# Mixture-of-experts tiles: straight full-width code on ScalarE and VectorE, the choice of width on PE alone

### Which function is being tuned?

```python
EXPERT_SIZES = [(4, 256), (4, 512)]
...
topw, sel = jax.lax.top_k(probs, TOP_K)
topw = topw / (topw.sum(-1, keepdims=True) + 1e-20)
onehot = sel[:, :, None] == jnp.arange(E)[None, None, :]
combine = jnp.sum(topw[:, :, None] * onehot, axis=1)
W1e, W2e = _stack_experts(w1, w2)          # padded to 512 with zeros
h = jnp.einsum('td,edw->tew', xf, W1e)
h = jnp.square(jax.nn.relu(h))
y = jnp.einsum('tew,ewd->ted', h, W2e)
out = jnp.einsum('ted,te->td', y, combine)
```

### Which lines change?

ScalarE and VectorE no longer read the table and choose. They run one straight list of 72 steps, all at width 512. PE chooses as before. In a narrow tile ScalarE and VectorE therefore work on 512 columns, of which PE writes and reads the first 256.

```diff
--- before.py
+++ after.py
@@ -1480,7 +1480,7 @@
                 need(act, added[u % RING], adds_before(turn, u) * 16)
                 nc.scalar.activation(y[:, u % RING], bank[6 + u % 2][:, 0:DIM], ACT.Copy).then_inc(y_ready, 1)
 
-            def step(words, turn, u, width):
+            def step(turn, u, width):
                 j = turn * SLOTS + u
                 take_relu(j, u, width)
                 x_high(j + AHEAD, u)
@@ -1493,8 +1493,8 @@
             x_high(0, 0)
             x_high(1, 1)
             w2_high(3)
-            act.wait_ge(table.ready, 1)
-            all_turns(act, step)
+            for j in range(TILES):
+                step(j // SLOTS, j % SLOTS, MAXW)
             act_high(TILES - 1, 1, MAXW)
             take_y(TILES // SLOTS - 1, SLOTS - 2)
             take_y(TILES // SLOTS - 1, SLOTS - 1)
@@ -1542,8 +1542,8 @@
             x_low(0, 0)
             x_low(1, 1)
             w2_low(3)
-            dve.wait_ge(table.ready, 1)
-            all_turns(dve, step)
+            for j in range(TILES):
+                step(j // SLOTS, j % SLOTS, MAXW)
             act_low(TILES - 1, 1, MAXW)
 
         @block.tensor
```

### Where does the old version spend its time?

How to read it: one execution, slowest core, us unless ns; L and a number is a source line. 1 busy time by engine, 2 the same in 40 slices (tenths; PEclk the granted TensorE clock), 3 DMA queues, 4 the chain that set the end, 5 groups by cost and what they waited for, 6 DMA issues and landing times. The chain is left out here.

```text
span 759.5 us, 16392 instructions
## 1 busy us (share of the span) xinstructions
PE 623.3 (82%) x4934; PEld 537.6 (71%) x4934; DVE 469.4 (62%) x1218; ACT 306.9 (40%) x666; POOL 337.4 (44%) x312
## 2 busy tenths in 40 slices
PE   0269487899999999999999998521999999898882
PEld 0169465787787877878878786410899999898872
DVE  0147467677977879787797876472645454455541
ACT  3124024435354253532535334303455454455541
POOL 6734134131461815518164271733254444466574
PEclk9999879999999999999999999955999999999997
DMA  7470488001110201102011010323254545466674
GB/s 235 130 206 3 83 228 292 3 8 49 58 56 9 80 27 56 55 14 89 9 56 55 21 63 1 129 102 90 51 87 72 86 77 81 79 103 108 102 117 47
DMA packets 38624, 61.11 MB, mean 80 GB/s; under 512 B 6282, under 2 KB 31890, under 8 KB 37906
## 3 DMA queue, kind: packets, MB, share of 16 engines
q1 hardware_dynamic: 23266, 36.80, 16.9%
q0 software_dynamic: 14976, 22.10, 15.8%
q10 hardware_dynamic: 288, 1.05, 0.4%
HBM read 30.54 MB, written 28.34 MB: 78 GB/s over the span
## 5 line engine op out<-in xcount | busy, mean ns | idle before, releaser
L1445 POOL DMA_INDIRECT out<-y,token_at x72 | 114.0, 1584 | 110.7 <-SPq L1425 109.5
L702 POOL DMA_INDIRECT queue_d<-row,slot x64 | 64.1, 1002 | 163.9 <-DVE slot L1014 146.8
L1524 DVE SCALAR_TENSOR_TENSOR act_w<-relu,queue_rows 128x512 f32<-128x512 f32 (+1 forms) x72 | 45.1, 627 | 101.1 <-ACT relu L1469 51.7
L1178 PE MATMUL bank<-xt_hi,w_first 128*128 128x512 f32 x256 | 94.2, 414 | 0.9 <-DVE second_half L892 0.9
L1178 PE MATMUL bank<-w_first,xt_hi 128*128 128x512 f32 x256 | 84.3, 411 | 2.4 <-DVE xt_lo L882 1.5
L694 POOL TENSOR_TENSOR second_half<-second_half,q_inv 128x512 f32<-128x512 f32 x64 | 64.9, 1040 | 43.1 <-DVE q_inv L901 43.0
L752 ACT ACTIVATE second_half<-second_half 128x512 f32<-128x512 f32 x64 | 40.3, 632 | 88.5 <-DVE second_half L892 88.2
L760 ACT ACTIVATE k_exps<-bank,k_negmax 128x512 f32<-128x512 f32 x64 | 44.2, 690 | 75.2 <-DVE k_negmax L908 75.1
L1566 PE MATMUL bank<-w_hi,a_hi 128*128 x220 | 68.1, 310 | 1.2 <-DVE a_lo L1530 1.1
L1566 PE MATMUL bank<-w_lo,a_hi 128*128 x220 | 61.8, 281 | 0.0
L1566 PE MATMUL bank<-w_hi,a_lo 128*128 x220 | 61.6, 280 | 0.0
(11 more groups left out here) (174 smaller groups left out, 1555.9 us busy)
## 6 DMA issues: line engine op xcount, KB each, us to landing
queue_rows<-queue_d SPq DMA_DIRECT2D x74, 129.0 KB, 3.0
store<-in_L_ffn_w SPq DMA_DIRECT2D x4, 1536.0 KB, 9.2
out<-res SPq DMA_DIRECT2D x8, 512.0 KB, 2.9
h_d<-store SPq DMA_DIRECT2D x7, 512.0 KB, 8.9
h_in<-h_d SPq DMA_DIRECT2D x7, 512.0 KB, 3.8
wqk<-in_L_attn_w_qkv SPq DMA_DIRECT2D x1, 2048.0 KB, 8.0
queue_d<-filler SPq DMA_DIRECT2D x1, 1290.0 KB, 11.9
out<-y,token_at POOLq DMA_INDIRECT x72, 3.9
```

The source lines that it names most:

```text
L702: pool.indirect_dma_start(out=queue_d, in_=row[:, t, c, :], in_offset=None, out_offset=bass.IndirectOffsetOnAxis(ap=slot[:, TT * c + t:TT ...
L1178: last = nc.tensor.matmul(o, a, c, start=(n == 1), stop=(n == 3 * len(pairs)))
L1445: pool.indirect_dma_start(out=out, in_=y[:, j % RING, :], in_offset=None, compute_op=ALU.add, out_offset=bass.IndirectOffsetOnAxis(ap=toke ...
L1524: nc.vector.scalar_tensor_tensor(out=act_w[:, u % 2, 0:width], in0=relu[:, u % 2, 0:width], scalar=rows[:, u, DIM:DIM + 1], in1=relu[:, u ...
```

### How fast was the old version?

| | |
|---|---|
| time, median of 3 runs | 762.55 us (759.83 to 763.77) |
| profiled execution: time | 761.26 us |
| its span | 759.5 us |
| busy: PE, PEld, DVE, ACT, POOL | 623.3, 537.6, 469.4, 306.9, 337.4 us |
| experts stage, tiles at width 512 | from about 533 to 662 us of the span |
| experts stage, tiles at width 256 | from about 663 us to the end |
| PE busy in 640 to 660 us, and in 680 to 700 us | 20.00 and 17.18 us |
| ACT waiting for an addition to land, 665 to 755 us | 12.6 us in 10 waits |

### Faster or slower?

The kernel now needs 1.2% more time.

| | before | changed |
|---|---|---|
| time, median of 4 runs each | 761.19 us (759.62 to 763.77) | 770.88 us (769.13 to 772.39) |
| ratio | | 1.012, 95% interval 1.0095 to 1.0145 |
| profiled execution: time, span | 761.26, 759.5 us | 771.46, 769.6 us |

The kernel is 1.2% slower, about 9.7 us by the medians. The time forecast was 767.5 us.

A forecast was written before the change was run, and what follows sets the result against it. PE was taken to bound the experts stage. 17 narrow pairs at 0.37 us (0.76 added less 0.39 slack) make 6.3 us, less 1.3 us absorbed: +5.0 us, 767.5 us, range 762 to 772, chance of slower 0.60.

The forecast's parts named there:

- PE sets the pace, and the choices of the other two engines were hidden: Experts stage: PE sets the pace; ScalarE and VectorE wait 0.80 and 1.38 us for it, so removing their choices saves nothing.
- The gap of PE between pairs is VectorE's choice: Narrow pairs, rival: VectorE's choice causes the 1.00 us gap; losing 0.6 us in 17 pairs gives about 752 us; faster: 0.08.
- The way to `a_lo` grows by 0.76 us: Narrow tiles: relu, square and a_lo at width 512 add 0.22 + 0.27 + 0.27 us between first product and a_lo.
- The slack was 0.39 us: Narrow pairs, second tile: a_lo ends 0.39 us before its product starts, leaving 0.37 us of delay to PE per pair.
- 1.3 us are absorbed by the additions: Part of the experts stage: ScalarE's stalls for scattered additions already hold PE back, absorbing an estimated 1.3 us of the delay.

### Why was the prediction right in its direction and short in its size?

The kernel became 1.2% slower (ratio 1.012, interval 1.0095 to 1.0145; medians 761.2 and 770.9 us) because ScalarE and VectorE work on 512 columns in the 34 narrow tiles where 256 matter. That lengthens the way from the first product of a tile, over relu, square, `x_lo` and `a_lo`, to PE's second product, and in the second tile of every pair PE stands and waits for `a_lo`. The distance from the first product to the second there went from 1.06 to 1.78 us. With the kernel before given nothing but the widths, its choices kept, it took 769.4 us beside 762.5 (ratio 1.0105, interval 1.0064 to 1.0147). With the straight code alone, at the old widths, it took 764.4 beside the same 762.5 (ratio 1.0014, interval 0.9986 to 1.0042), so the widths are the main cause and a part of up to 3 us for the straight code can't be excluded.

- **PE sets the pace, and the choices of the other two engines were hidden.** Right as far as can be told. The compare-and-branch of a choice took 0.04 us on ScalarE and 0.05 us on VectorE in the trace, both waited for PE when a pair began (0.80 and 1.38 us in the pair that was read), and removing their choices changed the time by nothing that can be told. The branch of PE's choice, 0.18 us in the median and up to 2.95 us, stayed. The Trainium skill, "Runtime: NRT & Kernel Launch", section "Instruction fetch mechanics", says that a taken branch whose target lies outside the instructions already fetched makes a stall, one reason why kernels prefer straight code. On ScalarE and VectorE the trace shows no such stall, as no branch took more than 50 and 63 ns; PE's long ones would fit, but no run shows that they are this stall.
- **The gap of PE between pairs is VectorE's choice** was the rival that would have saved time. It fell: with no choice on VectorE the gap is there at 1.04, 0.30 and 0.54 us in successive pairs of the changed kernel, as it was 1.02, 0.38 and 0.51. The prediction told of 1.00 us for every pair; that is the size only where PE also reads a word of the table, in every fourth pair. In the first tile of a pair PE has no wait for `a_lo`, as forecast: from its first to its second product it is 1.15 to 1.24 us in the changed kernel and was 1.16 to 1.27. But it is not the gap alone that covers it. Where the gap was 0.18 us, the `a_lo` of that tile ended 0.90 us before the second product, and 0.34 us would have done.
- **The way to `a_lo` grows by 0.76 us.** Right. Relu, square and `a_lo` grew by 0.22, 0.27 and 0.27 us. Counted from the first product of the second tile, `a_lo` ended after 702.14 - 701.47 = 0.67 us and now ends after 706.24 - 704.80 = 1.44 us, 0.77 later. The Trainium skill, "VectorE: DVE Perf Modes", section "The TRN2 errata — SBUF-src ops pay a fixed extra latency per instruction", gives (N + 151) / 0.96 ns for an fp32 `tensor_tensor`, which makes an estimate of 424 and 691 ns at 256 and 512 columns. The trace agrees within some 2%, 415 and 682 ns for `a_lo`.
- **The slack was 0.39 us.** This step failed. It took the distance between the recorded end of `a_lo` and the recorded start of the product for slack. When `a_lo` is what PE waits for, it starts 0.33 to 0.34 us after that end in most pairs, in the changed kernel as in those with one engine widened (0.38 to 0.50 in three pairs of each where PE also reads a word of the table). Of the 0.39 us only 0.05 were slack, so a pair costs 0.77 - 0.05 = 0.72 us and not 0.37. With the waits between additions taken out of both kernels, the pairs lie 0.71 us further apart, and the times are 12.2 us apart (757.1 and 769.3), that is 17 x 0.72. Widening the engines one at a time fits too: VectorE alone (0.54 us more work on the way) costs 0.47 us a pair, ScalarE alone (0.22 us more) 0.16 us. By the Trainium skill, "Perfetto Trace Analysis", section "Summary: the profiler window per engine type", what a semaphore takes to reach its waiter is hidden from the recorded window of a VectorE instruction. The 0.34 us between the two rows fits that; how much of it is the semaphore's, no run shows.
- **1.3 us are absorbed by the additions.** The mechanism was right and the term, an estimate, too small. In the kernel before, ScalarE waited 12.6 us for additions to land, and with additions that never wait for each other its 16 pairs shrank from 75.4 to 72.8 us. In the changed kernel there is no such wait, and its pairs do not shrink (83.7 and 84.1 us). So part of PE's delay fills time that was idle anyway, and the additions are less behind at the end. From the first narrow pair to the end, the profiles of the two kernels without those waits lie 101.63 - 89.71 = 11.92 us apart and those of the two kernels with them 103.47 - 96.54 = 6.93 us, which makes 5.0 us absorbed. By the medians it is 12.2 - 9.7 = 2.5 us, where the 9.7 itself is known to 7.2 to 11.0.

So the forecast was 17 x 0.37 - 1.3 = 5.0 us, and 9.7 were measured. With the cost of a pair put right it would have been 17 x 0.72 - 1.3 = 10.9 us and the time 773.5 us, outside the range of 762 to 772 us. That the measured time lies inside is in part luck: the absorption was put too small as well, and the two errors pulled against each other.

What stays open: 6.9 of the 10.1 us between the two profiles lie behind the start of the narrow pairs, and 0.4 in the wide tiles. The other 2.7 lie before the experts stage begins, in code that the change does not touch. Across eight profiles the beginning of that stage lay between 526.4 and 531.4 us: at 526.4 to 527.3 in the three kernels that keep their choices, and at 527.4 to 531.4 in the five with straight code. This order hints at a cost of the straight code in the early stages, but there is one profile of each kernel, the two latest come from another chip, and the times of the straight code alone show no difference that can be told, so it is not shown. The granted clock of the first 50 us was 1.00 in the profile of the kernel before and 0.77 in the changed one, but also 0.80 in the kernel that kept its choices at full width, which reached the stage at 526.6; so it is not shown either that this clock made the difference.

### What carries over to other kernels?

The distance from a producer's recorded end to a consumer's recorded start is not slack: subtract what the same pair of engines shows where the consumer really waits (0.34 us from VectorE to PE here), or a near-critical way looks safe. An engine that is busy half of the time, as VectorE with 10.9 us of 20, can still bind by its latency, so width added off the bottleneck is priced by the way back to the bottleneck and not by the engine's load. Removing a choice from engines that wait for another one anyway gained nothing here, and a delay put into the bottleneck was partly paid back where a second chain, the additions, held it up already.

### What did the hardware show that was not expected?

The same compare-and-branch took 38 ns in the median on ScalarE and 47 ns on VectorE, with maxima of 50 and 63 ns, while on PE's sequencer it took from 67 to 2952 ns, with a median of 179. And PE's product started 0.33 to 0.34 us after the recorded end of VectorE's result in most pairs, whereas VectorE starts very soon after ScalarE's relu: with VectorE alone widened, relu ended at 704.17 + 0.38 = 704.55 us and the square began at 704.59.
